# Moving VectorE's router sums and top two within a step of the routing stage

**Profile.** One profiled execution on the slowest core, in us unless ns is written; L12 is line 12 of the kernel. 1 busy time (PEld: TensorE's weight loads), 2 busy tenths in 40 slices (PEclk: granted clock), 3 DMA queues, 4 the chain that ended last, 5 costly groups with the idle time before them and its releaser, 6 DMA issues. The chain is left out here.

```text
span 1662.6 us, 31706 instructions
## 1 busy us (share of the span) xinstructions
PE 1502.7 (90%) x8951; PEld 1324.1 (80%) x8951; DVE 1325.5 (80%) x3470; ACT 1113.1 (67%) x2593; POOL 1047.5 (63%) x1161
## 2 busy tenths in 40 slices
PE   5799999999999999999999998699679999999994
PEld 4678888888888788888888887588579999999993
DVE  7788888888888788888888887377668998899882
ACT  3687887887887787887877878332156666666661
POOL 6568878878878878878878867546513222322321
PEclk9799999999999999999999999855589999999997
DMA  4000000000000000000000000112368878887775
GB/s 172 1 14 20 2 14 20 2 14 20 1 14 21 3 14 20 1 14 20 1 14 2 1 1 1 41 64 75 101 224 223 234 226 220 226 238 216 198 181 133
DMA packets 62033, 124.98 MB, mean 75 GB/s; under 512 B 20942, under 2 KB 21070, under 8 KB 61792
## 3 DMA queue, kind: packets, MB, share of 16 engines
q1 hardware_dynamic: 51408, 102.24, 19.4%
q0 software_dynamic: 10304, 20.59, 6.6%
q10 hardware_dynamic: 144, 0.07, 0.0%
HBM read 106.08 MB, written 24.71 MB: 79 GB/s over the span
## 5 line engine op out<-in xcount | busy, mean ns | idle before, releaser
L546 POOL TENSOR_SCALAR probs<-probs,row_inv 128x512 f32<-128x512 f32 (+3 forms) x512 | 302.0, 607 | 15.0 <-DVE row_inv L441 15.0
L313 ACT ACTIVATE probs<-probs,neg_max 128x512 f32<-128x512 f32 (+3 forms) x512 | 281.7, 552 | 28.3 <-DVE neg_max L434 25.3
L434 DVE CUSTOM_DVE_ANT_0 probs<-bank,causal 128x512 f32<-128x512 f32 (+3 forms) x512 | 220.7, 485 | 54.9 <-PE bank L208 53.9
L1246 POOL DMA_INDIRECT acc<-ctx_raw,idx x46 | 74.5, 1620 | 294.9 <-ACT ctx_raw L1399 280.6
L218 PE MATMUL bank<-ident,probs 128*128 128x128 f32 x1280 | 185.0, 275 | 60.0 <-DVE pt_lo L422 56.0
L422 DVE TENSOR_TENSOR pt_lo<-bank,pt_hi 128x512 fp32r<-128x512 f32 (+1 forms) x384 | 216.4, 591 | 26.3 <-ACT pt_hi L306 26.3
L218 PEld LDWEIGHTS bank<-ident,probs 128*128 128x128 f32 x1280 | 149.6, 141 | 96.5 <-DVE pt_lo L422 59.1
L537 POOL TENSOR_TENSOR rot<-rot,sin 128x512 f32<-128x512 f32 (+1 forms) x96 | 123.5, 1287 | 156.6 <-DVE rot L453 152.1
L1327 PE MATMUL bank<-xt_hi,gu_hi 128*128 128x256 f32 x736 | 208.6, 283 | 2.0 <-DVE xt_lo L422 1.5
L1327 PE MATMUL bank<-xt_hi,gu_lo 128*128 128x256 f32 x736 | 206.8, 281 | 0.0
L1327 PE MATMUL bank<-xt_lo,gu_hi 128*128 128x256 f32 x736 | 206.7, 281 | 0.0
(11 more groups left out here) (203 smaller groups left out, 4115.9 us busy)
## 6 DMA issues: line engine op xcount, KB each, us to landing
gu_raw<-in_gate_up SPq DMA_DIRECT2D x92, 512.0 KB, 4.4
dn_raw<-in_down SPq DMA_DIRECT2D x92, 256.0 KB, 3.7
w_raw<-in_wqkv SPq DMA_DIRECT2D x8, 768.0 KB, 4.4
w_raw<-in_wo_rows SPq DMA_DIRECT2D x8, 512.0 KB, 3.5
h_rows<-ln_h SPq DMA_DIRECT2D x16, 256.0 KB, 2.0
acc<-x_res SPq DMA_DIRECT2D x4, 1024.0 KB, 4.9
x_res<-in_x SPq DMA_DIRECT2D x3, 1024.0 KB, 11.2
ctx_raw<-in_ctx SPq DMA_DIRECT2D x2, 512.0 KB, 6.3
```

What stands on the lines that cost most here:

```text
L313: nc.scalar.activation(row, row, ACT.Exp, bias=neg_max[:, hb, i:i + 1], scale=-1.0, accum_out=row_sum[:, hb, i:i + 1]).then_inc(s["exp_don ...
L434: nc.vector.tensor_tensor_reduce(out=probs[:, hb, P_AT[i]:P_AT[i] + (i + 1) * P], in0=S_BANK[k][:, at:at + (i + 1) * P], in1=causal[:, (QB ...
L546: nc.gpsimd.tensor_scalar(row, row, row_inv[:, hb, i:i + 1], 0.0, ALU.mult, ALU.add).then_inc(s["pnorm_done"], 1)
```

**Old kernel.**

| what | value |
|---|---|
| median of 3 runs | 1660.87 us (1659.72 to 1661.71) |
| profiled execution, its time | 1664.38 us |
| profiled execution, its span | 1662.6 us |
| PE busy | 1502.7 us, 90% of the span |
| DVE busy | 1325.5 us, 80% |
| ACT busy | 1113.1 us, 67% |
| POOL busy | 1047.5 us, 63% |

**Task.**

```
x = x + self_attention(layernorm(x))
x = x + memory_attention(layernorm(x), ctx, mask)
h = layernorm(x)
logits = h @ router_weight.T + router_bias
top_vals, top_idx = jax.lax.top_k(logits, 2)
top_w = softmax(top_vals)
scores = zeros_like(logits).at[token, top_idx].set(top_w)
x = x + sum_e scores[:, e] * expert_e(h)
```

**Change tried.** In VectorE's program for one step of the routing stage, the five pieces `dve_logits`, `dve_logits_sum`, `dve_top`, `dve_top_at` and `dve_q_diff` move from between the pieces at the head of the step to directly behind `dve_ht`, the low parts of the transposed layer norm. Each keeps its step number and its semaphores. Nothing is added or removed, and the programs of the other engines stay.

```diff
-                    on(lambda t: dve_logits(dve, t), k, TOP_AT)
                     on(lambda t: dve_m_scores(dve, t), k, EXP_AT)
-                    on(lambda t: dve_logits_sum(dve, t), k, TOP_AT)
                     on_q(lambda q: dve_q_hot(dve, q), k, 1)
                     on(lambda t: dve_m_neg(dve, t), k, EXP_AT)
-                    on(lambda t: dve_top(dve, t), k, TOP_AT)
                     on_q(lambda q: dve_q_share(dve, q), k, 2)
                     on(lambda t: dve_x_mem(dve, t), k, ADD_AT)
-                    on(lambda t: dve_top_at(dve, t), k, TOP_AT)
-                    on_q(lambda q: dve_q_diff(dve, q), k, 0)
                     norms = [("m_", k, x_res[:, k, :], stats, mv, var_eps)] if k < TT else []
...
                     on(lambda t: dve_at(dve, t), k, READ_AT)
                     on(lambda t: dve_ht(dve, t), k, H_AT)
+                    on(lambda t: dve_logits(dve, t), k, TOP_AT)
+                    on(lambda t: dve_logits_sum(dve, t), k, TOP_AT)
+                    on(lambda t: dve_top(dve, t), k, TOP_AT)
+                    on(lambda t: dve_top_at(dve, t), k, TOP_AT)
+                    on_q(lambda q: dve_q_diff(dve, q), k, 0)
                     on(lambda t: dve_m_sum(dve, t), k, EXP_AT)
```

**Outcome.** Run time stayed within half a per cent, down by 0.31%.

| what | before | after |
|---|---|---|
| median | 1660.87 us (9 runs, 1658.55 to 1665.12) | 1655.89 us (9 runs, 1653.99 to 1657.81) |
| ratio of the times | | 0.9969, 95% interval 0.9960 to 0.9979 |
| profiled execution, its time | 1664.38 us | 1654.71 us |
| its span | 1662.6 us | 1653.0 us |
| its mean granted TensorE clock | 0.941 | 0.954 |

The change saves 5.0 us, 0.3%. The two profiled executions lie 9.7 us apart, more than the medians: the profiled one of before is among its slower executions and the profiled one of after among its faster. So the traces show where time goes, and the medians say how much.

What follows compares the result with a forecast made beforehand. A loop through the router product was taken to bind from step 8, with TensorE's limit next. Gains of 1.7 us before step 16 and 1.6 after made 3.3: 1660.9 - 3.3 = 1657.6 us, range 1655.2 to 1660.8.

Steps and rivals of the forecast that it cites:

- What bounds the stage: Routing steps 8 to 18: a loop of VectorE and TensorE through the router product binds, at 6.68 us a step.
- The split into 1.5 us of wait and 0.9 us of sums ahead of the residual sum: Head of VectorE's step: readout ends 1.5 us earlier, x_res not 0.9 us behind sums; starts up to 2.4 us earlier.
- TensorE becomes the limit again, at 6.23 us a step: Routing steps after the change: TensorE binds at 6.23 us, floor near 61 us, at most 5 to 6 us gained.
- the gain before step 16: Before step 16: about 1.7 us gained, since VectorE's placing and row work in steps 11 and 15 stays.
- Steps 16 to 19 and the tail: Steps 17 to 19: about 1.6 us gained through a new chain; behind it GpSimd's lanes start earlier, the tail only shifts.
- The strongest way to a slower end: TensorE's router product waits for sums behind the low part: 0.4 us in all 16 steps, no gain, 1667 us; slower 0.05.

**Why the prediction was nearly right, and what it missed.**

**The main cause.** In the kernel before, VectorE began each step of the routing stage with the router's sums, and so waited for TensorE's router product of the step before. The sum into the residual (`x_res`), the statistics and the next readout all stood behind that wait, 21.9 us of it between 1093 and 1184 us. The new place lets the residual sum follow the readout. Shown by a run: with the wait alone put back at the head of the step the kernel took 1662.18 us, level with before (ratio 0.9994, 0.9979 to 1.0010), where the change alone took 1656.02 us on the same chip. Part of what was won came through a higher granted clock that went with the new order; how much is estimated further on, and not shown.

**What bounds the stage.** The prediction said that a loop through the router product binds from step 8 on, with TensorE's own work close below. Right, as the run with the wait put back shows.

**The split into 1.5 us of wait and 0.9 us of sums ahead of the residual sum.** Both were counted as time that it could start earlier. Most of the 0.9 us went to pieces that stay where they are. Step 8 of the kernel before (its first two lines here) has the sums ahead of the residual sum, but nothing for a group of four tiles; step 9, from which the 0.9 us was read, has such pieces too (`one_hot` to `g_w`):

```profile
1113.02 0.17 DVE L1025 TENSOR_TENSOR logits<-bank,rb 128x8 f32<-128x8 f32 x1 [1.70 <-PE bank L936]
...
1113.57 0.74 DVE L1188 SCALAR_TENSOR_TENSOR x_res<-bank,m_inv,x_res 128x512 f32<-128x512 f32 x1
...
1119.87 0.22 DVE L1075 TENSOR_TENSOR one_hot<-top_f,iota 128x64 f32<-128x64 f32 x1
...
1120.23 0.17 DVE L1083 RECIPROCAL g_w<-g_den 128x4 f32<-128x4 f32 x1
```

In step 8 the residual sum starts 0.55 us after VectorE resumes. In the new order 0.35 us of that remains (from the memory scores' maximum at 1103.66 us to the residual sum at 1104.01), so the sums held it up by 0.2 us and not by 0.9. In exchange they lengthen the end of the step: at the upper clock level, with five matmuls a step added to both orders, VectorE's step without its wait is 4.52 us in the old order and 4.89 in the new.

**TensorE becomes the limit again, at 6.23 us a step. This is the step that failed.** It took the stage's granted clock of 0.50 as given, and so put the gain before step 16 at 1.7 us. After the change the clock in the trace was 0.82 between 1093 and 1112 us and 0.69 between 1112 and 1166 us. At the upper level TensorE's work is shorter and VectorE's 4.89 us are the limit. Where the clock is 0.50 in the new order too, between 1109 and 1117 us, TensorE is busy for all 8.00 us, as the prediction expected. In the two profiled executions the stretch from the product of step 5 to that of step 16 shrank from 73.24 to 64.64 us, 8.6 us. That pair overstates it, since the old order's profiled run had a mean clock of 0.941 and others reached 0.951.

**How the 5 us divide.** With five extra matmuls a step, which hold the clock up in both orders, the old order took 1659.8 and the new one 1656.3 us: 3.5 us for the order (2.8 by the ratios, whose intervals overlap), with 5.27 against 4.89 us a step in their traces. At equal mean clock without them the medians lie 2.5 us apart (0.948 to 0.951). The rest, some 1.5 to 2.5 us of the 5.0, went with the higher clock; in the set of runs on one chip, where the change was worth 6.1 us by the ratio, it is 2.6 to 3.6 us. There the old order had 0.939 to 0.951, the new one 0.949 to 0.956. This last part is inferred from runs that differ in clock. No run held the clock at the lower level in the new order, and no run shows why the new order is granted more. Times in the stage, one profiled execution each, in us between the starts of router products and, last, of GpSimd's lanes of the third group:

| kernel | clock, steps 5 to 12 | steps 5 to 12 | steps 12 to 16 | step 16 to the lanes |
|---|---|---|---|---|
| before | 0.50 | 45.52 | 27.72 | 19.01 |
| after, wait put back | 0.65 | 43.14 | 27.90 | 19.43 |
| before, five matmuls more a step | 1.00 | 39.86 | 27.66 | 20.98 |
| after | 0.74 | 39.22 | 25.42 | 18.00 |
| after, second profile | 0.70 | 39.48 | 25.84 | 18.02 |
| after, five matmuls more a step | 0.94 | 38.67 | 27.39 | 15.95 |

In steps 5 to 12 the upper clock level alone brings the old order 5.7 of the 6.3 us that the change brings, with the wait for the product at 0.75 us in place of 1.70 and TensorE's other work shorter too. So the clock's share may be larger than the medians give it: the added matmuls seem to cost time elsewhere (the products of steps 12 and 13 stand 9.92 us apart with them and 8.00 before). From the wait put back to the change, at clocks of 0.65 and 0.70, the same steps shrink by 3.7 us. In the last column the two kernels with added matmuls are not at one clock (0.55 and 0.81).

**Steps 16 to 19 and the tail.** The prediction gave them 1.6 us, through a new chain of transpose, high part, low part, sums and product. The trace has the chain as far as the sums (1164.00 us); from there it goes on through the residual sum (1165.63 us) and the readout before it reaches the next product on it (1169.06 us), at clock 0.50 in both kernels. From the product of step 16 to the start of GpSimd's lanes it takes 18.00 us after and 19.01 before: 1.0 us won, so this term was 0.6 too large. Behind it the tail only shifted, as forecast: from the experts' first transposes to the end it is 449.3 us against 449.9.

**The strongest way to a slower end** was the router product's new wait for the sums, put at 0.4 us a step. It is there, 0.34 to 0.36 us in steps at the upper clock level and 0.93 to 1.78 us in three of the last steps, where TensorE has less to do. It costs little, because the product no longer holds up the residual sum.

**The sum.** 3.3 us were forecast and 5.0 measured; 1657.6 against 1655.9 us. The forecast gave a gain of over 0.2% a chance of 0.45; it is 0.31%. That the two lie so close is in part luck: the gain before step 16 rested on a clock that did not stay, and the sums ahead of the residual sum and the last steps were counted too high.

**What to carry to other kernels.**

In a pipeline over steps, look at what the first instruction of an engine's step waits for: everything behind it in program order inherits that wait, also work whose inputs are ready. Put results that nobody needs soon (here the top two, used steps later) behind the work that feeds the other engine, and price it in its new place too: here a wait of 0.75 us went, and 0.37 us came back as small pieces that now wait for one another. Where a stage stands at the lower clock level, price the new step at both levels. When a term is read from one step of a pipeline, look at a second step for what else stood in it (0.9 us here, of which 0.2 belonged to the moved pieces).

**What the hardware showed.**

In the kernel before, TensorE's clock stayed at 0.50 over 19 us (1093 to 1112 us) in which the profile has it busy for 19.00 us, with router products of 16 columns, memory scores of 64, transposes of 128 and readouts of 512. It had fallen from 1.00 between 1000 and 1060 us to 0.73 between 1060 and 1076 us, where the engine was busy for 6.85 of 16 us. In the run with five bf16 matmuls of 512 columns more a step it was 1.00 in the same stage (between 1100 and 1124 us, busy 21.86 of 24.00 us). The Trainium skill, "TensorE: Matmul & The Clock Gate", Part 1, says that the clock is throttled by default and that activity releases it; by that alone one would have expected the upper level in those 19 us, and the trace has the lower. The four high-part matmuls of a product take 0.51 to 0.61 us at one level and 0.85 to 1.02 us at the other.

VectorE's small pieces overlap when they don't wait for one another: those between 1102.17 and 1102.72 us in the old order start 0.08 to 0.15 us apart, or together, though most take 0.15 us or more. Where each uses what the one before wrote, they start 0.19 to 0.20 us apart (1109.82, 1110.01, 1110.21 and 1110.41 us).

The old kernel's time goes with its mean clock: 1664.4 us at 0.939 to 0.943 against 1659.1 us at 0.948 to 0.951. That is as much as the change itself is worth, so a single pair of profiles (9.7 us apart here) cannot size such a change.
